# Perceiver block on eight cores: ScalarE normalises three context tiles of four, and VectorE takes GpSimd's low halves but for one group

**Profiler page.** One profiled execution on the slowest core, in us unless ns is written; L12 is line 12 of the kernel. 1 busy time (PEld: TensorE's weight loads), 2 busy tenths in 40 slices (PEclk: granted clock), 3 DMA queues, 4 the chain that ended last, 5 costly groups with the idle time before them and its releaser, 6 DMA issues. The chain is left out here.

```text
span 614.7 us, 16279 instructions; the slowest of 8 cores (613.6 to 614.8 us)
## 1 busy us (share of the span) xinstructions
PE 548.2 (89%) x6538; PEld 428.0 (70%) x6538; DVE 488.0 (79%) x718; ACT 390.8 (64%) x797; POOL 204.7 (33%) x249
## 2 busy tenths in 40 slices
PE   0338999999999999999999999999999997885786
PEld 0335689668957976896689569857976896564784
DVE  6998878887977987797879788887988775664786
ACT  0546676568766856775677568667866763472774
POOL 5136740372056007502730471066017401130222
PEclk9857999999999999999999999999999999765999
DMA  8921640362045216402631352154006200980000
GB/s 188 269 13 36 159 118 24 70 145 77 28 103 126 58 38 138 121 18 65 144 103 28 91 133 65 31 120 112 3 23 146 65 3 13 284 268 2 2 3 9
DMA packets 48490, 52.85 MB, mean 86 GB/s; under 512 B 7584, under 2 KB 35616, under 8 KB 47904
## 3 DMA queue, kind: packets, MB, share of 16 engines
q1 hardware_dynamic: 48416, 51.83, 34.6%
HBM read 23.36 MB, written 0.13 MB: 38 GB/s over the span
## 5 line engine op out<-in xcount | busy, mean ns | idle before, releaser
L664 DVE TENSOR_TENSOR PL<-PR 128x1024 f16<-128x1024 f32 x136 | 166.4, 1228 | 39.6 <-ACT PR L498 38.6
L651 DVE TENSOR_REDUCE maxes<-psS 128x2 f32<-128x1024 f32 x128 | 150.7, 1219 | 31.6 <-PE psS L807 31.6
L498 ACT ACTIVATE PR<-psS 128x1024 f32<-128x1024 f32 x136 | 139.7, 1027 | 45.8 <-PE psS L819 45.7
L380 POOL TENSOR_TENSOR K_lo<-Kf,K_hi 128x512 f16<-128x512 f32 x56 | 64.6, 1154 | 229.9 <-ACT Kf L464 228.3
L387 POOL TENSOR_TENSOR VP<-Vf,VP 128x256 f16<-128x256 f32 x136 | 92.3, 679 | 43.9 <-ACT VP L491 30.8
L830 PE MATMUL psK<-VP,PR 128*128 128x129 f16 x1088 | 84.6, 220 | 0.2 <-ACT PR L498 0.2
L819 PE MATMUL psS<-QA,KS 128*128 128x256 f16 x544 | 81.9, 273 | 0.9
L819 PE MATMUL psS<-QB,KU 65*128 65x256 f16 x544 | 80.6, 272 | 0.0
L830 PEld LDWEIGHTS psK<-VP,PR 128*128 128x128 bf16 x1088 | 71.5, 98 | 6.4 <-ACT PR L498 1.9
L725 PE MATMUL psV<-Wqkv_hi,XT_hi 128*128 128x128 f16 x544 | 75.0, 219 | 0.7
L725 PE MATMUL psV<-Wqkv_lo,XT_hi 128*128 128x128 f16 x544 | 74.8, 219 | 0.0
(11 more groups left out here) (261 smaller groups left out, 869.0 us busy)
## 6 DMA issues: line engine op xcount, KB each, us to landing
W_late<-in_experts SPq DMA_DIRECT2D x11, 768.0 KB, 12.5
KS<-K_hi SPq DMA_DIRECT2D x64, 128.0 KB, 2.3
KS<-K_lo SPq DMA_DIRECT2D x64, 128.0 KB, 2.4
KU<-K_hi SPq DMA_DIRECT2D x64, 128.0 KB, 2.4
W_early<-in_experts SPq DMA_DIRECT2D x6, 768.0 KB, 5.9
W_early<-in_ctx SPq DMA_DIRECT2D x4, 1024.0 KB, 11.3
Wqkv_raw<-in_L_xattn_Wkv SPq DMA_DIRECT2D x16, 128.0 KB, 3.5
Wqkv_raw<-in_L_xattn_Wq SPq DMA_DIRECT2D x8, 128.0 KB, 2.3
```

The costliest lines, as they stand in the source:

```text
L380: nc.gpsimd.tensor_tensor(K_lo[:, slot, cols], Kf[:, u % 2, 0:unit_width(u)], K_hi[:, slot, cols], ALU.subtract).then_inc(k_lo2, 1)
L498: nc.scalar.activation(PR[:, buf, :], psS[:, buf, :], ACT.Exp, scale=S_SCALE).then_inc(probs, 1)
L651: nc.vector.tensor_reduce(maxes[:, u, 2 * i:2 * i + 2], guesses[:, 2 * i:2 * i + 2, :], AX.X, ALU.max).then_inc(guess_read, 1)
L664: nc.vector.tensor_tensor(PL[:, buf, :], PR[:, buf, :], hi, ALU.subtract).then_inc(rest, 1)
```

**Old kernel.**

| | before |
|---|---|
| median of the runs | 617.48 us |
| profiled execution, its own time | 617.34 us |
| span of the profiled core | 614.8 us |
| TensorE matmuls busy | 548.2 us (89%) |
| VectorE busy | 488.0 us (79%) |
| ScalarE busy | 390.8 us (64%) |
| GpSimd busy | 204.7 us (33%) |

**Task.**

```python
def _L0_xattn_ref(x, latents, ln_m_g, ln_m_b, ln_l_g, ln_l_b, Wq, Wkv, Wout):
    heads, dim_head = (16, 64)
    scale = dim_head ** (-0.5)
    x = layer_norm(x, ln_m_g, ln_m_b)            # the context, 4 x 4096 x 256
    lat = layer_norm(latents, ln_l_g, ln_l_b)    # 4 x 256 x 256
    q = lat @ Wq
    kv = jnp.concatenate([x, lat], axis=1) @ Wkv
    k, v = jnp.split(kv, 2, axis=-1)
    q, k, v = (split_heads(q), split_heads(k), split_heads(v))
    attn = jax.nn.softmax(jnp.einsum('bhid,bhjd->bhij', q, k) * scale, axis=-1)
    out = jnp.einsum('bhij,bhjd->bhid', attn, v)
    return out.transpose(0, 2, 1, 3).reshape(b, m, heads * dim_head) @ Wout

x = x + _L0_xattn_ref(ctx_1024, _layernorm(x), ...)   # cross-attention
x = x + _L0_attn_ref(_layernorm(x), ...)              # self-attention, circulant weights
x = x + _L0_ffn_ref(_layernorm(x), ...)               # one shared and 16 routed experts, top 4
```

**Patch.** ScalarE normalises tiles 1, 2 and 3 of every context group (before: tile 3, and in even groups tile 2 too), and VectorE the first one. GpSimd takes the low halves of group 1 alone (before: all but one half of each even group), and VectorE takes the other sixteen. The activation that brings in ScalarE's Exp table moves from the end of its preparation to just behind the square root of the last chain of statistics. On VectorE that last chain moves ahead of the low half of the first weights and of group 2.

```diff
         def by_act(g, j):
 
-            return g > 0 and (j == 3 or j == 2 and g % 2 == 0)
+            return g > 0 and j >= 1
 
-        DVE_LO = [(g, DC - 1) for g in range(GROUPS) if g % 2 == 0]
-        POOL_LO = [(g, c) for g in range(GROUPS) for c in range(DC) if (g, c) not in DVE_LO]
+        POOL_LO = [(1, c) for c in range(DC)]
+        DVE_LO = [(g, c) for g in range(GROUPS) for c in range(DC) if (g, c) not in POOL_LO]
...
                 norm_step(4)
                 root(CHAIN0 + 2 * LN_STEPS + 3, slice(*CHAINS[2]))
+                nc.scalar.activation(spare[:, 3:4], gbs[:, 0, 0:1], ACT.Exp)
                 for g in range(3, GROUPS):
                     turn_step(g)
                     if g + 2 < GROUPS:
                         norm_step(g + 2)
-
-                nc.scalar.activation(spare[:, 3:4], gbs[:, 0, 0:1], ACT.Exp)
...
                 for n in range(3 * QUARTER, NTC):
                     stats_step(n)
+                chain(2, nothing)
                 dve.wait_ge(w_hi, 1)
                 nc.vector.scalar_tensor_tensor(W_lo[:, 0], W_raw[:, :, :, :], W_UP, W_hi[:, 0], ALU.mult,
                                                ALU.subtract).then_inc(w_lo, 1)
                 high_step(2)
-                chain(2, nothing)
                 for g in range(3, GROUPS):
```

**Predicted.** VectorE bounds the preparation, slowed by GpSimd; relieved, ScalarE becomes the limit. Group 3's turning from 35.2 us plus 14.9 us of ScalarE work puts the first product near 53.9; its 3.6 us lead gives 613.9 us, range 612.0 to 616.3.

**After the run.** Run time went down by 0.63%.

The changed kernel takes 614.09 us in the median (before 617.68 us in the same comparison), 3.6 us less. The ratio of the two is 0.9937 with a 95% interval of 0.9926 to 0.9947, which makes it 3.9 us, or 0.6%, faster. The profiled execution took 613.21 us with a span of 610.5 us.

The account below looks back on a forecast made before the run.

Parts of the forecast that it names:

- The hold-up: In the preparation GpSimd slows VectorE: a low half took 1.52 us, but VectorE's own price is 0.55 to 0.6 us.
- ScalarE as the next limit: In the preparation ScalarE pays 1.58 for three tiles and 1.43 for two turned halves, 3.0 us a group, against VectorE's 2.25.
- The row of six turnings and four normalisations: On ScalarE from group 3, starting near 35.2 us: turnings at 1.43, normalisations at 1.58, 14.9 us, done near 50.3 us.
- The first product: TensorE's first product of queries and keys, after the preparation, can begin near 53.9 us instead of 57.59.
- All of it reaches the end: TensorE has no idle time after the first product in the first pair, so all of the 3.6 us reaches the end.
- The order of the chain: Chain 2, ahead of the weights' low half, lets the root run near 33.6 us; group 3's turning starts near 35.2, not 37.80.
- the table load: ScalarE's Exp table load of 1.28 us follows the root and no longer stands ahead of the first query eviction.
- The way to a slower kernel: In the preparation, low halves at 1.5 us on VectorE add over 6 us against some 3 saved; end near 621 us.

**Why the prediction was right.**

**The cause.** VectorE's work up to the end of the preparation set the start of the attention, and GpSimd made that work longer: its subtraction holds VectorE's instructions until it has ended. The change relieves VectorE twice, by taking that neighbour away and by giving tiles to ScalarE. With the low halves alone moved the kernel took 614.39 us (one run), with the normalisations alone moved 614.93 us, both from about 617.9 us, so each part alone brings 3.0 to 3.4 us. The whole change brings 3.6 to 3.9 us. In the traces, where the differences are clearer, the first product of queries and keys comes 3.3 us earlier with the low halves alone moved, 2.8 us with the tiles alone, 3.3 us with both, and 4.6 us with both and the new order. So the second relief adds nothing at that point while the old order stands, since ScalarE's row and TensorE's projections then end last; the new order takes 1.3 us off that row.

| kernel | low halves | tiles | order | us | first product, median of cores | end of the attention, median of cores |
|---|---|---|---|---|---|---|
| before | old | old | old | 617.68 to 617.98 | 57.60 | 456.69 |
| low halves moved | new | old | old | 614.39 | 54.28 | 453.39 |
| tiles moved | old | new | old | 614.93 | 54.77 | 453.84 |
| low halves and tiles | new | new | old | 614.13 | 54.35 | 453.42 |
| low halves and order | new | old | new | 614.51, 615.34 | 54.40 | 453.46 |
| tiles and order | old | new | new | 614.77 | 54.58 | 453.65 |
| after | new | new | new | 614.09 | 53.03 | 452.08 |

The order alone, with both reliefs left out, was not run.

**The hold-up, right, and shown.** The prediction read from the trace that a low half of 512 columns costs VectorE about 0.6 us and not 1.52 us, since it ended 0.55 us after GpSimd's. Without GpSimd two took 1.28 us. With fourteen useless subtractions added on GpSimd two took 3.20 us and the kernel 627.29 us. The groups of VectorE's instructions from 34 to 57 us in the span, core 4, before and then after (count, busy us, mean ns):

```profile
L583 DVE CAST XT_hi<-PR 128x512 f16<-128x512 f32 x14 | 7.1, 553 | 0.0
L575 DVE TENSOR_SCALAR W_early<-W_early,mean,rstd 128x256 f32<-128x256 f32 x10 | 6.9, 740 | 0.0
L587 DVE TENSOR_TENSOR XT_lo<-PR,XT_hi 128x512 f16<-128x512 f32 x4 | 6.1, 1526 | 0.1
```

```profile
L586 DVE TENSOR_TENSOR XT_lo<-PR,XT_hi 128x512 f16<-128x512 f32 x14 | 9.0, 683 | 0.0
L582 DVE CAST XT_hi<-PR 128x512 f16<-128x512 f32 x14 | 5.4, 420 | 0.7 <-ACT PR L429 0.7
L574 DVE TENSOR_SCALAR W_early<-W_early,mean,rstd 128x256 f32<-128x256 f32 x4 | 1.6, 406 | 0.0
```

Before, 28 of these instructions take 20.1 us; after, 32 take 16.0 us. Ten more low halves cost 2.9 us more of busy time, while the mean of every kind falls. The Trainium skill, "GPSIMD Engine Reference", Key points, says that GpSimd shares its SBUF interfaces with VectorE and contends with instructions that have two SBUF inputs or run in a two-port mode; low halves, tiles and casts of this trace agree (1.53, 1.24 and 1.71 us for two, in the run with the low halves put back). Instructions of VectorE that read PSUM and one tile of SBUF were not held: the first low half of the keys took 0.68 us from 64.66 while GpSimd's own ran from 63.93 for 1.48 us, in the run with the added subtractions.

**ScalarE as the next limit, right.** Forecast was 3.0 us a group, measured 2.80. The row of six turnings and four normalisations was forecast at 14.9 us and took 14.17 (34.63 to 48.80), because each instruction begins before the one ahead has fully ended; the sum added durations where starts should have been counted. The row began 0.6 us earlier than forecast (34.63 for 35.2). ScalarE was done at 48.80, forecast near 50.3, though 35.2 and 14.9 add up to 50.1 only.

**The first product, mis-sized by 1 us.** It was forecast at 53.9 and came at 52.93 on core 4, with a median of 53.03 over the cores. The lead was 4.6 us and not 3.6 to 3.7. Of the 1.5 us that ScalarE was early, a third was lost again behind it, at a place for which the prediction had no term of its own: TensorE's projections for the first queries and keys. They started slowly, with two products of 128x512 at 1.06 us until the clock had risen and at 0.59 us from then on, and the first product came 4.1 us after ScalarE was done on core 4, not 3.6.

**"All of it reaches the end", right through the attention, open behind it.** From the first product to the end of the attention the cores took 399.0 to 399.1 us before and after, so the lead of 4.6 us is whole there. Self-attention and experts then took 156.9 to 158.2 us before and 157.3 to 158.5 us after, with up to 1.3 us between cores of one execution, and the slowest core gives the time. The span of the profiled core gained 4.3 us, the median of the runs 3.6 us. The total of 613.9 us (614.09 measured) is so good in part by luck: a lead taken 1 us too small was passed on as if nothing behind it could change it.

**The order of the chain, right where it acts, not seen in the time.** The prediction let the earlier chain carry 2.6 us of the sum (turning of group 3 at 35.2 for 37.80) and took the table load off the path of the first query. With both put back and the rest kept, ScalarE's row began 1.1 us later, the first product came 1.3 us later and so did the end of the attention (medians of the cores), and the kernel took 614.13 us against 614.09 us. In the traces, then, the order is 1.3 us of the 4.6 us; a difference of this size in the time is neither shown nor excluded by runs that lie between 613.0 and 614.8 us. Beside one relief alone the order brings next to nothing: with the tiles moved the first product came at 54.77 under the old order and 54.58 under the new, with the low halves moved at 54.28 and 54.40. There VectorE's total work ends last, and a reordering takes nothing off it.

**The way to a slower kernel, refuted.** It was that a low half costs VectorE 1.5 us even with GpSimd silent, 621 us. Two low halves in 1.28 us close it.

**What to carry to other kernels.**

A duration that is longer than its likes, and that ends a fixed time after another engine's instruction, is a wait and not a price: look for rows of the same shape without the neighbour before costing a move. Where VectorE is the limit, an elementwise subtraction on GpSimd is not free work; here taking it back made VectorE do more instructions in less time. Two reliefs of the same engine do not add up once the next engine is near: alone they moved the first product by 3.3 and 2.8 us, together by 3.3. And a reordering that brought at most 0.2 us beside one of them brought 1.3 us beside both, so a step that looks worthless in one kernel has to be measured again when the limit has moved. A lead of about a microsecond is better followed by one event on all cores than by the time of the slowest core.

**What was not expected of the hardware.**

A memset by GpSimd holds VectorE too, but only some of its instructions. In the kernel before GpSimd fills one row of 8704 half-precision values (first fence), and VectorE's scaling of two columns waits for its end (second fence):

```profile
2.70 7.34 POOL L355 MEMSET KU<- 1x8704 f16 x1
```

```profile
5.47 0.15 DVE L49 TENSOR_TENSOR lnw<-x_stats 128x2 f32<-128x2 f32 x1
5.54 0.15 DVE L50 TENSOR_TENSOR x_mean<-x_stats 128x2 f32<-128x2 f32 x1
5.73 4.34 DVE L51 TENSOR_SCALAR x_mean<-x_mean 128x2 f32<-128x2 f32 x1
...
10.12 0.16 DVE L54 TENSOR_TENSOR lnw<-lnw 128x2 f32<-128x2 f32 x1
```

The two-input additions ran beside the memset at 0.15 us, while the scaling, which needs one input, ended with it near 10.07. The run with the added subtractions repeats it: a memset of GpSimd from 10.62 for 1.80 us made a scaling of two columns last 1.22 us (11.22 to 12.44) that elsewhere takes 0.17, and the two products ahead of it, at 0.16 us, passed. All steps behind it were 1.1 us late. The Trainium skill, "SBUF — State Buffer", Terms, speaks of a port pair that VectorE and GpSimd hold exclusively for a whole instruction, and in "Who interferes with whom" the page says that a VectorE instruction with two SBUF inputs contends with a GpSimd instruction that reads SBUF and not with one that only writes it. The trace agrees with both: a memset only writes, the two-input additions beside it took 0.15 us, and the scaling waited 4.34 us. Moving the 7.34 us memset out of VectorE's way was not tried.
